# The sums of a softmax, in the last group of a gated block: from VectorE's reductions to products on TensorE

## The chip, the cores and the metric

The kernel runs on one core of a Trainium2 chip. The metric is the device time of one execution in microseconds (us); of several executions the median is taken. A profile is of one execution, whose own time is given with it.

## What is computed

Two gated layers on `x` (16 sequences of 128 tokens, 128 features), with a context of 120 rows a sequence. Cut to what matters:

```python
x = x + tanh(g_xattn[0]) * L0_xattn(layernorm(x), ctx_1024, ...)
x = x + tanh(g_ffn[0])   * L0_ffn(layernorm(x), ...)
x = x + tanh(g_xattn[1]) * L1_xattn(layernorm(x), ctx_1024, ...)
x = x + tanh(g_ffn[1])   * L1_ffn(layernorm(x), ...)
```

The second attention (`L1_xattn`) is the one that changes:

```python
STRIDE_LIST = [1, 2, 4, 8, 1, 2, 4, 8, 1, 2, 4, 8, 1, 2, 4, 8]
for h in range(16):
    s = STRIDE_LIST[h]
    K_h = K[:, h, ::s, :]
    V_h = V[:, h, ::s, :]
    scores = einsum('btd,bsd->bts', Q[:, h], K_h) * scale
    attn = softmax(scores, axis=-1)
    head_outs.append(einsum('bts,bsd->btd', attn, V_h))
out = stack(head_outs, axis=2).reshape(B, T, D_MODEL)
return out @ Wo.T + bo
```

Head h sees every s-th context row: 120, 60, 30 or 15 keys. For two sets of 8 heads (a half) that makes 2 x 225 = 450 columns of scores a token.

## The kernel before, in words

The 16 sequences go in four groups of four. Each engine has a program of its own, written from one list of steps (`steps`, `end_steps`, `tail_steps`): a step has a name, and each engine that has a function of that name issues it there. Semaphores order the engines; each PSUM bank has a "full" and a "moved" count (`wait_full`, `wait_moved`, `wait_free`), and `wait_all_moved` waits for the last moves of several tiles. While group t is in the second half of the block (the `b_` steps), group t+1 is in the first half (the `a_` steps). The last group has nothing beside its second half; this stretch is the tail, and `tail_steps` sets its order. In the tail `b_warm` steps issue products on TensorE whose results nobody reads.

The second attention of one sequence b, by steps:

- `b_scores` (TensorE, L1483): 128 tokens x 450 scores for each of two halves, into a pair of banks; VectorE takes the maximum by head (L956).
- `b_shift` (VectorE, L970): scores minus maximum, into `p1` (in the tail, odd sequences into `p1_more`).
- `b_exp` (ScalarE, L1195): the exponential in place.
- `b_probs`: TensorE turns the probabilities (8 transposes, L1258), so that keys lie on partitions; in the tail ScalarE copies both halves from the banks into `p1T` (L1200). VectorE adds up the probabilities over the keys of each head, four reductions over 2 x 2 heads each, into `sums` (L980).
- `b_mix` (TensorE, L1502): 8 products of the values `vd` with `p1T`, by half and block of keys; the mix of two sequences lies in one bank (bank 7 for half 0 of the group, bank 4 for half 1). ScalarE copies it out once both are there (L1207).
- `b_merge` (L987, L990): VectorE takes the reciprocal of the sums, TensorE turns the mix back, and VectorE multiplies. `b_merge_turn`, `b_out1`, `b_ln4_stats`, `b_ln4`, `b_turn4` follow: the output product (L1530), the residual (L859) and the next layer norm.

`vd` holds the values by block of keys: block k = 0 and 1 is head 0 and head 4 of the half with all 120 rows, block 2 the two heads with 60 rows each, block 3 the four heads with 30 and 15 rows. `mask_b3` and `mask_b4` are 0/1 masks that say which row of block 2 and 3 belongs to which head.

The set-up of the constants runs on GpSimd at the start (`a_setup`, L609 to L674), one operation after the other: `step` lets the next one start when the one before has ended. `a_xb` (L692) follows: it adds the bias to x of group 0, and the sync engine loads x and the context of group 1 into the same buffers once that is done (`load_a`).

Of the kernel before, what the change touches and what calls it, by code (L numbers as in the profile page):

```python
# [15 lines left out]
P = 128  # L16
# [5 lines left out]
def gated_layers(nc, x, ctx_rows, g_xattn, g_ffn, ln_l_w, ln_l_b, ln_c_w, ln_c_b, wq0, wkv0, wo0, bo0,  # L22
# [36 lines left out]
    with es:  # L59
        def sb(name, shape, dt=F32):  # L60
            return es.enter_context(nc.sbuf_tensor(name, shape, dt))
# [10 lines left out]
        head_mask = sb("head_mask", [P, 2, HALF])  # L72
        mask_b3 = sb("mask_b3", [P, 2, 2, DH1])
        mask_b4 = sb("mask_b4", [P, 2, 2, 2, DH1])
        exp_sel = sb("exp_sel", [P, EB // 4, P], F16)
        part_scale = sb("part_scale", [P, 1])
        iota_i = sb("iota_i", [P, E], I32)
# [198 lines left out]
        def in_tail(t):  # L276
            return t == G - 1
# [112 lines left out]
        def wait(eng, name, t, k):  # L390

            wait_at_least(eng, sems[name], t * per[name] + k)
# [81 lines left out]
        def tail_steps():  # L474

            yield from [*[("b_g2", i) for i in range(UNITS // 2)], ("b_warm", 3, 2), ("b_down2",),
                        ("b_ln3_stats",), ("b_k1",), ("b_v1", 0), ("b_ln3",), ("b_warm", 15, 2), ("b_turn3",), ("b_v1", 1), ("b_v1", 2), ("b_kmask",), ("b_q1",), ("b_v1", 3),
                        ("b_warm", 2, 2)]
            yield from [("b_scores", 0), ("b_shift", 0), ("b_exp", 0), ("b_scores", 1), ("b_shift", 1), ("b_exp", 1)]
            yield from [("b_warm", 11, 7), ("b_probs", 0), ("b_scores", 2), ("b_warm", 3, 7), ("b_mix", 0), ("b_shift", 2), ("b_probs", 1), ("b_exp", 2), ("b_scores", 3), ("b_mix", 1)]  # L480
            yield from [("b_merge", 0), ("b_shift", 3), ("b_merge_turn", 0), ("b_probs", 2), ("b_exp", 3), ("b_out1", 0), ("b_ln4_stats", 0)]
            yield from [("b_warm", 1, 4), ("b_mix", 2), ("b_probs", 3), ("b_ln4", 0), ("b_warm", 3, 3), ("b_mix", 3), ("b_turn4", 0), ("b_merge", 1)]
            yield from [("b_warm", 6, 3), ("b_gate", 0)]
            first, second = (half_steps(u) for u in range(2))
            yield from first[0:2]
            yield ("b_merge_turn", 1)
            yield from [("b_gate_turn", 0), *first[2:4]]
            yield from [("b_out1", 1), ("b_ln4_stats", 1), ("b_gate_pick", 0), *first[4:9], ("b_ln4", 1), *first[9:13]]
            yield from [("b_bc", 0, 0), ("b_scale", 0, 0), ("b_scale", 1, 0), ("b_turn4", 1), ("b_scale", 2, 0), ("b_scale", 3, 0)]
            yield from [("b_down4", EB + j, 0) for j in range(SB)]  # L490
            yield from [("b_gate", 1), *second[0:2], ("b_down4", 0, 0), ("b_gate_turn", 1), *second[2:4], ("b_down4", 1, 0), ("b_bc", 1, 0)]
            for i in range(4):
                yield from [("b_scale", 4 + i, 0), *second[4 + i:5 + i], ("b_down4", 2 + i, 0)]
            yield from [("b_gate_pick", 1), *second[8:11], ("b_down4", 6, 0), ("b_down4", 7, 0), *second[11:13], ("b_out", 0), *second[13:]]
            yield ("b_bc", 0, 1)
            yield from [("b_scale", j, 1) for j in range(4)]
            yield from [("b_down4", EB + j, 1) for j in range(SB)]
            yield from [("b_down4", 0, 1), ("b_down4", 1, 1), ("b_bc", 1, 1)]
            for i in range(4):
                yield from [("b_scale", 4 + i, 1), ("b_down4", 2 + i, 1)]  # L500
            yield from [("b_down4", 6, 1), ("b_down4", 7, 1), ("b_out", 1)]
# [87 lines left out]
        def _(pool):  # L589
            def step(ins):  # L590

                ins.then_inc(s_pool, 1)
                pool_steps[0] += 1
                pool.wait_ge(s_pool, pool_steps[0])

            def select(view, pattern, base, mult, op, fill):
                step(pool.affine_select(out=view, in_=view, compare_op=op, fill=fill, base=base,
                                        pattern=pattern, channel_multiplier=mult))
# [9 lines left out]
            def a_setup(t):  # L608
# [11 lines left out]
                pool.memset(mask_b4[:], 1.0)  # L620
                pool.memset(exp_sel32[:], 0.0)
                pool.memset(row_block, 1.0)
                step(pool.memset(disp[:], 0.0))
                pool.sem_inc(s_zero, 1)
                select(of_seq[:], [[-4, 32]], 0, 1, ALU.is_ge, 0.0)
# [27 lines left out]
                for i in range(2):  # L653
                    m4 = mask_b4[:, :, :, i, :]
                    k, first = KEYS[2 + i], [0, 2 * KEYS[2]][i]
                    select(m4, [[0, 2], [-k, 2], [0, DH1]], -first, 1, ALU.is_ge, 0.0)
                    select(m4, [[0, 2], [k, 2], [0, DH1]], first + k - 1, -1, ALU.is_ge, 0.0)

                e4 = exp_sel32[:].rearrange("p g (s n) -> p g s n", s=2)
                for r in range(4):  # L660
# [88 lines left out]
        def _(dve):  # L749
# [209 lines left out]
            def b_shift(t, b):  # L959
                s, dst = scores1(t, b), p1_of(t, b)  # L960
                if in_tail(t) and b == 1:
                    dve.memset(p1_more[:, :, KHALF:], 0.0)
                wait(dve, "max_ready", t, b + 1)
                before = b - 1 if in_tail(t) else b
                if before > 0:
                    wait(dve, "sums_ready", t, before)
                    if in_tail(t):
                        wait_full(dve, ("p1T", before - 1, 1), t)
                for i in range(4):
                    last = dve.tensor_tensor(by_keys(dst[:], i), by_keys(s, i),  # L970
                                             by_heads(mx[:], i).unsqueeze(3).broadcast_to([P, 2, 2, KEYS[i]]), ALU.subtract)
                last.then_inc(sems["shifted"], 1)

            def b_probs(t, b):
                wait(dve, "p1_ready", t, b + 1)
                if not in_tail(t):
                    wait_full(dve, ("p1T", b, 1), t)
                    dve.tensor_copy(p1T_of(t)[:, 1, :], bank(("p1T", b, 1), t)[0:S]).then_inc(moved_of(("p1T", b, 1), t), 1)
                for i in range(4):
                    last = dve.tensor_reduce(by_heads(sums[:, b], i), by_keys(p1_of(t, b)[:], i), AX.X, ALU.add)  # L980
                last.then_inc(sems["sums_ready"], 1)

            def b_merge(t, u=None):
                n, g, name = tok_of(u), group_of(u), of("mix_n", u)
                heads = len(seqs(u)) * H1
                wait(dve, "sums_ready", t, g.stop)
                dve.reciprocal(rsum[:, g], sums[:, g]).then_inc(sems["rsum_ready"], 1)  # L987
                dve.wait_ge(sems["rsum_ready"], t + 1 + later(u))
                wait_full(dve, name, t)
                dve.tensor_tensor(mix_n_of(t)[:, n].rearrange("p (a c) -> p a c", c=DH1),  # L990
                                        bank(name, t)[:, 0:n.stop - n.start].rearrange("p (a c) -> p a c", c=DH1),
                                        rsum[:, g].rearrange("p b h -> p (b h)").unsqueeze(2).broadcast_to([P, heads, DH1]),
                                        ALU.mult).then_inc(moved_of(name, t), 1)
# [254 lines left out]
        def _(pe):  # L1248
# [237 lines left out]
            def b_probs(t, b):  # L1486
                wait(pe, "p1_ready", t, b + 1)
                for h in range(2):
# [2 lines left out]
                        last = turn(bank(("p1T", b, h), t)[0:S, k * N:(k + 1) * N], p1_of(t, b)[:, h, k * S:(k + 1) * S])  # L1491
                    last.then_inc(full_of(("p1T", b, h), t), 1)

            def b_mix(t, b):
                u = b // 2 if in_tail(t) else None
                name, i = of("mix", u), b - seqs(u)[0]
                if i == 0:
                    wait_free(pe, name, t)
                wait_all_moved(pe, [("p1T", b, h) for h in range(2)] + [("v1", j) for j in range(GB) if b == 0], t)
                for k in range(KBLK):  # L1500
                    for h in range(2):
                        last = pe.matmul(bank(name, t)[64 * h:64 * h + 64, i * N:(i + 1) * N], vd[:, b, k, h, :],  # L1502
                                         p1T_of(t)[:, h, k * N:(k + 1) * N], start=(k == 0), stop=(k == KBLK - 1))
                if b == seqs(u)[-1]:
                    last.then_inc(full_of(name, t), 1)
# [90 lines left out]
            def b_warm(t, n, k):  # L1596

                for i in range(n):
# [3 lines left out]
            run(pe, {"b_warm": b_warm, "a_late": a_late, "n_turn": n_turn, "a_q": a_q, "a_k": a_k, "a_v": a_v, "a_scores": a_scores, "a_den":  # L1602
                     a_den, "a_av": a_av, "a_spread": a_spread, "a_wo": a_wo, "a_turn2": a_turn2, "a_s2": a_s2, "b_g2": b_g2,
                     "b_down2": b_down2, "a_c3": a_c3, "b_k1": b_k1, "b_turn3": b_turn3, "b_q1": b_q1, "b_v1": b_v1, "b_scores":
                     b_scores, "b_probs": b_probs, "b_mix": b_mix, "b_merge": b_merge, "b_merge_turn": b_merge_turn, "b_out1":
                     b_out1, "b_turn4": b_turn4, "b_gate": b_gate, "b_gate_turn": b_gate_turn, "b_up4": b_up4, "b_dT": b_dT,
                     "b_bc": b_bc, "b_down4": b_down4})

# [29 lines left out]
```

## Time and profile before

| | |
|---|---|
| median of 3 executions | 434.08 us (432.41 to 434.56) |
| profiled execution | 434.07 us |
| its span, first to last instruction | 432.3 us |
| mean granted clock of TensorE | 0.984 |
| busy: TensorE products, weight loads | 385.1 us, 311.3 us |
| busy: VectorE, ScalarE, GpSimd | 292.6, 227.6, 86.4 us |

The page gives each engine's busy time. A matmul's weight load has rows of its own (PEld), beside the matmuls (PE); the ends of matmuls are modelled, so the distance from start to start tells more than a duration. A product of f32 has two rows (x2) for each instruction of the program, a transpose one. The chain that ended last is followed back from the last instruction, at each step to what released it.

### The profile page before, as it was taken

What the parts mean: (1) busy time and instruction counts of PE and PEld (TensorE: products, weight loads), DVE (VectorE), ACT (ScalarE), POOL (GpSimd) and SP (SyncE); (2) the same over time, 40 slices, a digit from 0 to 9 for tenths busy, and PEclk for the clock granted to TensorE, in tenths of its full rate; (3) what the DMA queues carried; (4) which work ended last, traced back from release to release, by engine and by line L of the source; (5) the groups of instructions that cost most, each with busy time, mean ns of one, the idle gap of its engine ahead of it and who ended that gap; (6) DMA issues with size and microseconds to landing.
All of it is one profiled execution on the core that took longest, in us unless ns stands there. A gap on an engine that the chain in (4) does not pass through costs nothing.

```text
span 432.3 us, 9104 instructions
## 1 busy us (share of the span) xinstructions
PE 385.1 (89%) x3564; PEld 311.3 (72%) x3564; DVE 292.6 (68%) x923; ACT 227.6 (53%) x400; POOL 86.4 (20%) x178
## 2 busy tenths in 40 slices
PE   0699879589999999999999999999999999988786
PEld 0487668467787778877777778877877787756676
DVE  3734655457787968775878769667669685588654
ACT  2547341594666427766655257945664265235531
POOL 4874200404020023121200105040000231400100
PEclk9999899689999999999999999999999999999999
DMA  6811000200000000110000000000000000000000
GB/s 193 217 42 50 2 3 0 71 0 1 2 3 2 2 1 24 29 44 2 2 2 2 2 0 24 26 0 2 2 3 2 0 3 24 2 0 2 1 2 26
DMA packets 16722, 8.77 MB, mean 20 GB/s; under 512 B 4760, under 2 KB 16424, under 8 KB 16552
## 3 DMA queue, kind: packets, MB, share of 16 engines
q1 hardware_dynamic: 16680, 8.19, 6.9%
q8 instruction: 29, 0.48, 0.4%
q14 instruction: 13, 0.11, 0.1%
HBM read 7.14 MB, written 1.05 MB: 19 GB/s over the span
## 4 chain that ended last, share of the span: by engine, by line
PE 61%; DVE 17%; POOL 8%; ACT 6%; issue 5%; DMA 1%; SPq 0%; POOLq 0%; DVEq 0%
PE ps L1591 8%; PE ps L1251 7%; PE ps L1258 7%; PE ps L1255 6%; PE ps L1252 6%; PE ps L1342 5%; PE ps L1395 4%; PE ps L1371 4%; PE ps L1502 3%; DVE b_nrm L884 3%; PE ps L1483 3%; PE ps L1359 3%; ACT probs L1139 2%; POOL b_rs L699 2%; DVE xs L859 2%
## 5 line engine op out<-in xcount | busy, mean ns | idle before, releaser
L697 POOL TENSOR_TENSOR b_rs<-b_mv,eps 128x4 f32<-128x4 f32 (+1 forms) x13 | 2.6, 200 | 243.3 <-DVE b_mv L878 243.3
L1145 ACT COPY qT<-ps 128x512 f32<-128x512 f32 x32 | 18.7, 585 | 44.8 <-PE ps L1371 44.8
L836 DVE TENSOR_SCALAR probs<-probs 120x512 f32<-120x512 f32 x64 | 25.9, 424 | 23.3 <-ACT probs L1139 21.5
L1591 PE MATMUL ps<-down_w,hid 128*128 128x128 f32 x320 | 40.2, 278 | 0.0
L1591 PEld LDWEIGHTS ps<-down_w,hid 128*128 128x128 f32 x320 | 37.7, 191 | 1.7 <-issue 0.7
L1139 ACT ACTIVATE probs<-ps 120x512 f32<-120x512 f32 x64 | 33.2, 598 | 3.3 <-PE ps L1342 3.3
L1231 ACT ACTIVATE hid<-ps 128x512 f32<-128x512 f32 (+1 forms) x50 | 25.4, 512 | 15.4 <-PE ps L1255 13.6
L1371 PEld LDWEIGHTS ps<-probs,v 120*64 120x64 f32 x512 | 28.5, 139 | 6.9 <-issue 6.9
L1395 PE MATMUL ps<-wo_s,qT 128*128 128x128 f32 x256 | 32.0, 279 | 0.6 <-DVE qT L855 0.6
L1342 PE MATMUL ps<-qT,kT 64*120 64x128 f32 x512 | 32.2, 275 | 0.0
L1371 PE MATMUL ps<-probs,v 120*64 120x128 f32 x512 | 32.1, 279 | 0.0
L1395 PEld LDWEIGHTS ps<-wo_s,qT 128*128 128x128 f32 x256 | 29.7, 192 | 2.7 <-DVE qT L855 1.5
L1342 PEld LDWEIGHTS ps<-qT,kT 64*120 64x120 f32 x512 | 29.1, 180 | 3.5 <-issue 2.1
L956 DVE TENSOR_REDUCE mx<-ps 128x4 f32<-128x480 f32 (+1 forms) x64 | 20.7, 386 | 15.5 <-PE ps L1483 15.4
L1151 ACT CAST xt_hi<-ps 128x512 fp32r<-128x512 f32 (+1 forms) x13 | 7.1, 548 | 33.2 <-PE ps L1258 33.2
L1359 PE MATMUL ps<-probs,den_sel 120*32 120x128 f32 x512 | 19.0, 285 | 5.6 <-DVE probs L836 5.6
L855 DVE TENSOR_TENSOR qT<-ps,qT 128x512 f32<-128x512 f32 x32 | 20.2, 684 | 5.0 <-PE ps L1384 4.9
L1065 DVE TENSOR_TENSOR hid<-ps,hid 128x512 f32<-128x512 f32 (+1 forms) x40 | 20.8, 574 | 3.4 <-PE ps L1582 3.3
L1159 ACT ACTIVATE hid<-ps,up_c,fcol 128x512 f32<-128x512 f32 x24 | 16.5, 781 | 10.1 <-PE ps L1255 10.1
L1135 ACT COPY v<-ps 120x512 f32<-120x512 f32 x32 | 18.0, 612 | 6.7 <-PE ps L1255 6.2
L1359 PEld LDWEIGHTS ps<-probs,den_sel 120*32 120x32 f32 x512 | 13.3, 113 | 11.4 <-DVE probs L836 10.6
L884 DVE TENSOR_SCALAR b_nrm<-xs,b_mv,b_rs 128x128 f32<-128x128 f32 x48 | 17.9, 433 | 2.2 <-POOL b_rs L699 2.0
(268 smaller groups left out, 930.2 us busy)
## 6 DMA issues: line engine op xcount, KB each, us to landing
c_in<-in_ctx_dram SPq DMA_DIRECT2D x8, 240.0 KB, 3.2
x_in<-in_x_dram SPq DMA_DIRECT2D x4, 256.0 KB, 2.6
kT<-in_L_xattn_Wkv_dram SPq DMA_DIRECT2D x1, 1024.0 KB, 8.6
hid<-in_L_ffn_w_dram SPq DMA_DIRECT2D x2, 512.0 KB, 5.1
out_dram<-xs SPq DMA_DIRECT2D x3, 256.0 KB, 2.3
kT<-in_L_xattn_Wq_dram SPq DMA_DIRECT2D x1, 512.0 KB, 6.5
wo_s<-in_L_xattn_Wo_dram SPq DMA_DIRECT2D x1, 512.0 KB, 7.0
hid<-in_L_ffn_sfc_dram SPq DMA_DIRECT2D x3, 128.0 KB, 4.8
```

The costliest lines, as they stand in the source:

```text
L836: dve.tensor_scalar(probs[:, c], probs[:, c], EXP_LOW, EXP_HIGH, ALU.max, ALU.min).then_inc(sems["p_ready"], 1)
L884: last = dve.tensor_scalar(b_nrm[:, b, :], src[:, b, :], b_mv[:, b, 0:1], b_rs[:, b:b + 1], ALU.subtract, ALU.mult)
L1139: act.activation(probs[:, c], bank(("s", b, c))[0:S].rearrange("p (i n) -> p i n", i=4), ACT.Exp, scale=DH ** -0.5).then_inc(moved_of(("s" ...
L1251: pe.matmul(dst, hi, rhi, start=True, stop=False)
L1252: pe.matmul(dst, lo, rhi, start=False, stop=False)
L1255: return pe.matmul(dst, hi, rlo, start=False, stop=True)
L1258: return pe.transpose(dst, src, ident[0:rows, 0:rows])
L1342: last = pe.matmul(bank(("s", b, c + s))[0:S, i * N:(i + 1) * N], kT[r, pair, rows], qT[r, pair, b * N:(b + 1) * N], start=True, stop=True)
L1359: last = pe.matmul(bank("den")[32 * j:32 * j + 32, 0:N], den_sel[0:S, b, r, :], p_of(4 * r + j), start=(b == 0 and r == 0), stop=(b == GB ...
L1371: last = pe.matmul(bank(("av", b, i))[64 * s:64 * s + 64, a * N:(a + 1) * N], v0[:, b % 2, h * DH:(h + 1) * DH], p_of(h), start=True, stop ...
L1395: last = pe.matmul(bank("wo")[:, b * D:(b + 1) * D], qT[:, i, b * N:(b + 1) * N], wo0_s[:, i, :], start=(i == 0 and b == 0), stop=(i == PA ...
L1591: last = pe.matmul(bank(name, t)[:, j * D:(j + 1) * D], hid[:, i, b * N:(b + 1) * N], down_w[:, i, :], start=(i == EB and j == 0), stop=(i ...
```

## The change

In the tail the sums over keys no longer come from VectorE. A new step `b_sums` on TensorE, ahead of each `b_mix`, multiplies the turned probabilities (as weights, 120 x 128) with a 0/1 matrix `one_sel` of 8 columns a block: column j of a half is 1 where the row belongs to head j. The result, 128 tokens x 8 heads a half, goes into columns 256 to 287 of the bank of the mix. `b_merge` takes the reciprocal from there, once the mix was copied. The other groups keep the reductions. GpSimd makes `one_sel` in the set-up.

```diff
+        one_sel = sb("one_sel", [P, KBLK, HALF])
...
-            yield from [("b_warm", 11, 7), ("b_probs", 0), ("b_scores", 2), ("b_warm", 3, 7), ("b_mix", 0), ("b_shift", 2), ("b_probs", 1), ("b_exp", 2), ("b_scores", 3), ("b_mix", 1)]
+            yield from [("b_warm", 11, 7), ("b_probs", 0), ("b_scores", 2), ("b_warm", 3, 7), ("b_sums", 0), ("b_mix", 0), ("b_shift", 2), ("b_probs", 1), ("b_exp", 2), ("b_scores", 3), ("b_sums", 1), ("b_mix", 1)]
             yield from [("b_merge", 0), ("b_shift", 3), ("b_merge_turn", 0), ("b_probs", 2), ("b_exp", 3), ("b_out1", 0), ("b_ln4_stats", 0)]
-            yield from [("b_warm", 1, 4), ("b_mix", 2), ("b_probs", 3), ("b_ln4", 0), ("b_warm", 3, 3), ("b_mix", 3), ("b_turn4", 0), ("b_merge", 1)]
+            yield from [("b_warm", 1, 4), ("b_sums", 2), ("b_mix", 2), ("b_probs", 3), ("b_ln4", 0), ("b_warm", 3, 3), ("b_sums", 3), ("b_mix", 3), ("b_turn4", 0), ("b_merge", 1)]
...
+                pool.memset(one_sel[:], 0.0)
...
+                for k in range(2):
+                    step(pool.memset(one_sel[:, k, 4 * k:4 * k + 1], 1.0))
+                sel = one_sel[:].rearrange("p k (j i) -> p k j i", i=4)
+                step(pool.tensor_copy(sel[:, 2, :, 1:2], mask_b3[:, 0, :, 0:1]))
+                step(pool.tensor_copy(sel[:, 3, :, 2:4], mask_b4[:, 0, :, :, 0]))
...
                 if before > 0:
-                    wait(dve, "sums_ready", t, before)
                     if in_tail(t):
                         wait_full(dve, ("p1T", before - 1, 1), t)
+                    else:
+                        wait(dve, "sums_ready", t, before)
...
             def b_probs(t, b):
+                if in_tail(t):
+                    return
                 wait(dve, "p1_ready", t, b + 1)
...
-                wait(dve, "sums_ready", t, g.stop)
-                dve.reciprocal(rsum[:, g], sums[:, g]).then_inc(sems["rsum_ready"], 1)
+                if u is None:
+                    wait(dve, "sums_ready", t, g.stop)
+                    total = sums[:, g]
+                else:
+                    wait_moved(dve, of("mix", u), t)
+                    total = bank(of("mix", u), t)[:, 2 * N:2 * N + 2 * H1].rearrange("p (b h) -> p b h", b=2)
+                dve.reciprocal(rsum[:, g], total).then_inc(sems["rsum_ready"], 1)
...
+            def b_sums(t, b):
+                name = of("mix", b // 2)
+                wait_free(pe, name, t)
+                wait_all_moved(pe, [("p1T", b, h) for h in range(2)], t)
+                for h in range(2):
+                    for k in range(KBLK):
+                        at = 2 * N + (b % 2) * H1 + h * HALF
+                        pe.matmul(bank(name, t)[:, at:at + HALF], p1T_of(t)[:, h, k * N:(k + 1) * N], one_sel[0:S, k, :],
+                                  start=(k == 0), stop=(k == KBLK - 1))
```

How the instructions move. On TensorE in the tail, from the scores of sequence 2 to the first transpose of the merge (`v` is the buffer that holds `p1T` in the tail, `kT` the one that holds q and the mix); before:

```order
L1483 MATMUL ps<-kT 128x450 [waits shifted]
L1483 MATMUL ps<-kT 128x450
L1599 MATMUL ps<-up_hi 128x512 x3
L1502 MATMUL ps<-v,vd 64x128 [waits bank3_moved,bank1_moved,bank4_moved,bank0_moved,bank7_moved]
L1502 MATMUL ps<-v,vd 64x128 x7
L1258 MATMUL ps<-ident,probs 120x128 [waits bank0_moved,p1_ready]
```

and with the change (line numbers move by 15 to 25):

```order
L1498 MATMUL ps<-kT 128x450
L1624 MATMUL ps<-up_hi 128x512 x3
L1516 MATMUL ps<-one_sel,v 128x8 [waits bank1_moved,bank0_moved,bank7_moved]
L1516 MATMUL ps<-one_sel,v 128x8 x7
L1527 MATMUL ps<-v,vd 64x128 [waits bank3_moved,bank1_moved,bank4_moved,bank0_moved,bank7_moved]
L1527 MATMUL ps<-v,vd 64x128 x7
L1273 MATMUL ps<-ident,probs 120x128 [waits bank0_moved,p1_ready]
```

Eight products stand between the filler and the mix of sequence 0; they wait for the two copies of `p1T` (banks 0 and 1), as the mix does. The same stands ahead of the mix of sequences 1, 2 and 3.

On VectorE in the tail, from the maxima of sequence 3 back to the sums of sequence 1; before:

```order
L970 TENSOR_TENSOR p<-ps,mx 128x2x30
L980 TENSOR_REDUCE sums<-probs 128x4 [waits p1_ready]
L980 TENSOR_REDUCE sums<-probs 128x4 x3
L956 TENSOR_REDUCE mx<-ps 128x4 [waits shifted,s1_done]
L956 TENSOR_REDUCE mx<-ps 128x4 x3
L987 RECIPROCAL rsum<-sums 128x32 [waits sums_ready]
L990 TENSOR_TENSOR kT<-ps,rsum 128x256 [waits bank5_full,rsum_ready]
L970 TENSOR_TENSOR probs<-ps,mx 128x2x240 [waits bank1_full,sums_ready,max_ready]
```

and with the change:

```order
L979 TENSOR_TENSOR p<-ps,mx 128x2x30
L964 TENSOR_REDUCE mx<-ps 128x4 [waits shifted,s1_done]
L964 TENSOR_REDUCE mx<-ps 128x4 x3
L1002 RECIPROCAL rsum<-ps 128x32 [waits bank7_moved]
L1005 TENSOR_TENSOR kT<-ps,rsum 128x256 [waits bank5_full,rsum_ready]
L979 TENSOR_TENSOR probs<-ps,mx 128x2x240 [waits bank1_full,max_ready]
```

The four reductions are gone (in the tail four times), the reciprocal reads PSUM and waits for ScalarE's copy of the mix (bank 7).

On GpSimd in the set-up (`mask_b` are the masks, `xs` the buffer in which the next constant is made); with the change:

```order
L598 AFFINE_SELECT mask_b<-mask_b 128x4x8 [waits pool_step] x4
L662 MEMSET one_sel 128x1 [waits pool_step] x2
L664 COPY one_sel<-mask_b 128x2 [waits pool_step]
L665 COPY one_sel<-mask_b 128x2x2 [waits pool_step]
L598 AFFINE_SELECT xs<-xs 128x256 [waits pool_step] x8
```

Before, the selects on `xs` stood right behind those on `mask_b`; four small operations, each behind the end of the one before, are new there.

## Rows read from the trace of the kernel before

**Rows 1.** The page, busy us of each engine, share of the span, instructions.

```profile
PE 385.1 (89%) x3564; PEld 311.3 (72%) x3564; DVE 292.6 (68%) x923; ACT 227.6 (53%) x400; POOL 86.4 (20%) x178
```

**Rows 2.** The chain that ended last, 361 to 400: start us, us, what.

```profile
361.17 3.57 PE ps L1591 x32
...
388.25 1.09 PE ps L1502 x16
389.34 1.02 PE ps L1258 x8
390.36 0.96 PE ps L1483 x4
391.32 1.02 PE ps L1502 x16
...
398.92 1.11 PE ps L1502 x16
400.05 0.37 ACT kT L1207
```

**Rows 3.** Timeline of VectorE, 386 to 398: start us, us, what, idle before it.

```profile
386.00 1.26 DVE L980 TENSOR_REDUCE sums<-p 128x4 f32<-128x480 f32 x4
...
392.57 0.34 DVE L987 RECIPROCAL rsum<-sums 128x32 f32<-128x32 f32 x1
393.38 0.42 DVE L990 TENSOR_TENSOR kT<-ps,rsum 128x256 f32<-128x256 f32 x1 [0.46 <-PE ps L1258]
...
397.29 1.24 DVE L980 TENSOR_REDUCE sums<-probs 128x4 f32<-128x480 f32 x4
```

**Rows 4.** Timeline of ScalarE, 386 to 393.

```profile
386.12 0.96 ACT L1195 ACTIVATE probs<-probs 128x900 f32<-128x900 f32 x1 [1.76 <-DVE probs L970]
386.98 1.05 ACT L1200 COPY v<-ps 120x512 f32<-120x512 f32 x2
...
392.39 0.37 ACT L1207 COPY kT<-ps 128x256 f32<-128x256 f32 x1 [0.50 <-PE ps L1502]
```

**Rows 5.** Timeline of TensorE: the transposes of the merge of half 0.

```profile
392.86 0.41 PE L1258 MATMUL ps<-ident,kT 128*128 128x128 f32 x2 [0.52 <-issue]
```

**Rows 6.** Groups by line and shape: count, busy us, mean ns of one.

```profile
L1359 PE MATMUL ps<-probs,den_sel 120*32 120x128 f32 x512 | 19.0, 285 | 5.6 <-DVE probs L836 5.6
...
L1591 PEld LDWEIGHTS ps<-down_w,hid 128*128 128x128 f32 x320 | 37.7, 191 | 1.7 <-issue 0.7 <-DVE hid L1065 0.5
...
L1359 PEld LDWEIGHTS ps<-probs,den_sel 120*32 120x32 f32 x512 | 13.3, 113 | 11.4 <-DVE probs L836 10.6 <-issue 0.7
...
L1502 PEld LDWEIGHTS ps<-v,vd 120*64 120x64 f32 x64 | 3.5, 136 | 2.9 <-issue 2.2 <-ACT v L1200 0.7
```

**Rows 7.** The chain that ended last, in the set-up, 37 to 47.

```profile
37.12 1.29 POOL xb L692
...
38.87 3.15 DMA c_in<-in_ctx_dram
...
42.25 1.43 DVE a_stat L791 x7
...
45.06 1.93 PE ps L1359 x32
```

**Rows 8.** Timeline of GpSimd in the set-up.

```profile
14.60 0.23 POOL L619 MEMSET mask_b<- 128x32 f32 x1
14.66 0.24 POOL L620 MEMSET mask_b<- 128x64 f32 x1
...
18.66 1.06 POOL L634 TENSOR_TENSOR low_row<-low_row,of_seq 128x1 f32<-128x1 f32 x1
...
35.09 0.20 POOL L669 CAST iota_f<-iota_i 128x16 f32<-128x16 int32 x1
35.34 0.40 POOL L670 CAST exp_sel<-xs 128x256 f16<-128x256 f32 x1
```

**Rows 9.** Busy us of each engine by stretch (x instructions), then clock, DMA, GB/s.

```profile
41.20:44.60 3.40, 1.18 (x6) 0.59 (x4) 2.52 (x19) 1.80 (x4) 0.16 (x1) 1.00 0.07 19
44.60:48.10 3.50, 3.04 (x44) 2.52 (x46) 2.28 (x9) 0.00 (x0) 2.11 (x3) 0.54 0.00 0
...
392.00:397.00 5.00, 3.76 (x41) 2.86 (x35) 4.50 (x17) 2.73 (x5) 0.00 (x0) 1.00 0.00 0
```

More of the change, by code:

```diff
@@ L974, in b_probs @@
             def b_probs(t, b):
+                if in_tail(t):
+                    return
                 wait(dve, "p1_ready", t, b + 1)
-                if not in_tail(t):
-                    wait_full(dve, ("p1T", b, 1), t)
-                    dve.tensor_copy(p1T_of(t)[:, 1, :], bank(("p1T", b, 1), t)[0:S]).then_inc(moved_of(("p1T", b, 1), t), 1)
+                wait_full(dve, ("p1T", b, 1), t)
+                dve.tensor_copy(p1T_of(t)[:, 1, :], bank(("p1T", b, 1), t)[0:S]).then_inc(moved_of(("p1T", b, 1), t), 1)
                 for i in range(4):
@@ L1604, in _ @@
                      "b_down2": b_down2, "a_c3": a_c3, "b_k1": b_k1, "b_turn3": b_turn3, "b_q1": b_q1, "b_v1": b_v1, "b_scores":
-                     b_scores, "b_probs": b_probs, "b_mix": b_mix, "b_merge": b_merge, "b_merge_turn": b_merge_turn, "b_out1":
+                     b_scores, "b_probs": b_probs, "b_sums": b_sums, "b_mix": b_mix, "b_merge": b_merge, "b_merge_turn": b_merge_turn, "b_out1":
                      b_out1, "b_turn4": b_turn4, "b_gate": b_gate, "b_gate_turn": b_gate_turn, "b_up4": b_up4, "b_dT": b_dT,
```

## The prediction

> **What bounds the kernel now.** I read the page's busy shares first, then the chain that ended last in order of time, then the timelines of the engines around the tail's attention, and last the start of the program.
>
> TensorE is busy for 89% of the span, VectorE for 68% [rows 1]. So the end is mostly TensorE's, but shares say nothing of one stage. The stage is the tail's second attention, at 380 to 400 us. The chain there [rows 2] goes over TensorE in one unbroken piece: the mix of sequence 0 at 388.25, the transposes of sequence 1 (L1258), the scores of sequence 3 (L1483), the mix of sequence 1, each starting where the one before ended. Later it takes the mix of sequence 3 at 398.92, then ScalarE's copy at 400.05 and all that follows. The reader should see that no row of the sums over keys (L980) stands in it.
>
> The sums do fill VectorE: four groups, the first at 386.00 for 1.26 us, the last at 397.29 for 1.24 us [rows 3]. What ends the wait before the first mix is something else. The mix reads p1T, which ScalarE copies out of the bank at 386.98 to 388.03 [rows 4], behind the exponential of sequence 1 (386.12); that exponential waits for the shift of sequence 1, which stands ahead of the first sum on VectorE. The other place where VectorE releases TensorE here is the product of the merge at 393.38; its idle of 0.46 us before that was ended by TensorE's transposes (L1258) [rows 3], so a VectorE that is free earlier would only wait longer.
>
> A second place counts: the set-up. GpSimd builds the constants one after another, and only then adds the bias to the first x (L692, 37.12 to 38.41), which frees the buffer for the load of the second group. The chain goes through it [rows 7]: GpSimd's addition, the load that lands at 42.02, VectorE's statistics, and TensorE's denominators at 45.06. In 41.2 to 44.6 TensorE is busy 1.18 of 3.40 us [rows 9]. Whatever is added to GpSimd's set-up comes out at the end, one for one.
>
> **The parts.**
>
> *Sums taken off VectorE*: four groups, 4 x 1.26 = 5.0 us of VectorE. What lies behind each moves up: the maxima of sequence 2 can start when the scores of sequence 2 are there, some 0.7 us earlier, and the residual of half 0 when its product is there. Neither is in the chain: the exponential of sequence 2 stands on ScalarE behind the copies of sequence 1, and those come from TensorE; the residual feeds a layer norm that TensorE turns only after the mix of sequence 3. I take 0. The bounds are 0 and 5.0 us of gain.
>
> *Sums put on TensorE*: each `b_sums` has 8 products of f32. The mix also has 8 products in the program and x16 in the profile [rows 2]: two passes each, every pass with its own weight load. So 16 passes a group, 64 in all. A pass loads 120 x 128 of p1T as weights and then streams 8 columns of one_sel. No row of before has so few columns after such a load. The weight loads price it [rows 6]: 191 ns for 128 columns, 136 for 64, 113 for 32. From 64 to 128 columns a load grows by 55 ns, 0.86 ns a column, so about 110 ns of a 128-column load is the loading itself and some 80 ns a fixed latency that overlaps. Full-width f32 passes in a row confirm the pace: 32 passes of L1591 in 3.57 us, 112 ns each [rows 2]. There the 128 streamed columns take about as long as the load, so the row alone cannot say which of the two sets it; but the load does not shrink with the columns streamed. I take 112 ns: 16 x 0.112 = 1.79 us, and 0.1 us for the step from one group to the next (the 8 transposes at 389.34 take 1.02 us, against 8 x 0.112 = 0.90). A group is 1.9 us. The lower bound of a pass is the narrow one, L1359: 19.0 us over 512 passes, 37 ns [rows 6], a group of 0.6 us. The upper bound is loads that don't overlap at all, 191 ns, a group of 3.1 us.
>
> What of it lies beside other work? TensorE's idle stretches here come after the mix (ScalarE's copy at 392.39 [rows 4], then VectorE's product), but the new groups stand ahead of the mix and wait for the same copies as the mix. The fillers (`b_warm`) ran before those copies are done. So all four groups push what is behind them: the mix, the transposes, the scores and maxima of sequence 3, the merge. 4 x 1.9 = 7.6 us.
>
> *The reciprocal* now waits for ScalarE's copy of the mix and reads the bank. Behind it VectorE holds the merge's product and the shift of sequence 3. Before, that product waited for transposes that themselves wait for the same copy: the copy ends at 392.76 [rows 4], the transposes run 392.86 to 393.27 [rows 5], the product starts at 393.38. The reciprocal, 0.34 us [rows 3], fits between 392.8 and 393.2. I take 0; without that cover it would cost 2 x 0.34 us. The waits for `sums_ready` in the tail's shifts go away; behind them the same shifts now wait for the scores.
>
> *Set-up*: one more memset in the row of memsets, 0.06 us (14.60 to 14.66 [rows 8]), and four stepped operations of a few columns. A stepped one of 16 columns starts at 35.09 and the next at 35.34: 0.25 us each, 1.0 us. Upper bound 1.06 us each (L634, in a stretch where such a step was slow [rows 8]), 4.2 us; lower 0.5 us for all. None of it is hidden [rows 7]: 1.06 us.
>
> **The sum.** The profiled execution took 434.07 us, as the median of the runs shown, 434.08. 434.07 + 0 + 7.6 + 1.06 = **442.7 us**, slower by 2.0%.
>
> **Rivals.**
>
> *A. The short passes are cheap.* If a load hides behind what came before it, a pass costs as the narrow ones do, 37 ns [rows 6]: four groups of 0.6 are 2.4 us, and 434.07 + 2.4 + 1.06 = 437.5. For it: those passes do run at that pace. Against: their loads are 32 columns wide, and load time follows width in the same rows. The Trainium skill, "TensorEngine Tiling (Array Packing)", section "Instruction Overhead", has a rule of this kind: a matmul with one column takes as long as one with 60, about 60 cycles, whatever the load. By that page alone 64 passes would be an estimated 1.6 us. Chance 0.10.
>
> *B. The clock falls.* TensorE was granted 1.2 GHz (0.54 in the row) at 44.6 to 48.1, after the stretch in which it was busy 1.18 of 3.40 us; the tail runs at 2.4 GHz throughout, with 3.76 of 5.00 us busy at 392 to 397 [rows 9]. The new groups mostly load weights and stream little. If the clock falls around 396, then sums 2, mix 2, transposes 3, sums 3 and mix 3 (1.9 + 1.1 + 1.0 + 1.9 + 1.1 = 7.0 us) take up to twice as long: 442.7 + 3.5 to 7.0, that is 446 to 450, taken as 448. The Trainium skill, "TensorE: Matmul & The Clock Gate", section "A second HAM failure mode: psum-queue depth-cycling", tells of frequent small idle stretches between groups of matmuls that make the clock go to and fro. No row of the tail shows it so far. Chance 0.12.
>
> *C. VectorE was the bound after all, so it is not slower.* The place is the row of maxima, shifts and sums at 381 to 398, where VectorE hardly rests. If all 5.0 us came off the chain and the new groups cost the lower bound, 434.07 - 5.0 + 2.4 + 1.06 = 432.5, no change that counts. It decides once a group costs under (5.0 - 1.06)/4 = 1.0 us, 62 ns a pass. Against it: the chain shows no sum [rows 2], and the load rows say 110. Chance 0.05, of which 0.02 for clearly faster.
>
> *D. The set-up steps are slow*, 1.06 us each: 434.07 + 7.6 + 4.3 = 446.0. Chance 0.04. That the sums stay on VectorE in the tail is no rival: the order shows the four groups gone.
>
> **How the numbers follow.** Forecast 0.69, its own range 440.5 to 444.5 (passes of 95 to 125 ns). To keep no more than 2 in 10 out I go down to 438.5, halfway into A, and up to 447.0, into B and over D. Slower by over 0.5% (2.2 us; about what a measurement of this kernel can tell from no change): the forecast, A, B and D, 0.95, less a little for a pass cheaper than A's: 0.94. Within 0.5%: 0.04. Faster: 0.02.
>
> **What would show it.** In the new profile: four groups x16 of the new line, each 1.8 to 1.9 us from its first pass to the mix, in the chain; weight loads of about 182 to 190 ns at a pace of 110; the scores of sequence 3 some 1.9 us and the mix of sequence 3 some 7.6 us later against the first mix; VectorE idle where the sums were; the reciprocal ending before the merge's transposes; GpSimd's L692 addition about 1 us later, and TensorE's denominators with it. Groups near 0.6 us mean A, a granted clock under 1.00 after 390 us means B. The prediction would be wrong if the mix groups kept their distance, that is if something other than TensorE's queue set the time between them.

## The result, and the profile after

| | before | changed |
|---|---|---|
| median | 433.85 us (432.41 to 434.56, 4 runs) | 446.56 us (444.41 to 446.91, 4 runs) |
| profiled execution | 434.07 us | 446.91 us |
| its span | 432.3 us | 445.2 us |
| mean granted clock | 0.984 | 0.969 |

The changed kernel is slower: ratio 1.0287, 95% interval 1.0244 to 1.033, or 12.7 us. Of all executions below, one of the run "Set-up behind the bias" took 631.82 us at a mean granted clock of 0.569 and is left out of its numbers. The page after, busy time of each engine, answers to [rows 1]:

```profile
PE 398.5 (90%) x3628; PEld 323.6 (73%) x3628; DVE 288.8 (65%) x907; ACT 227.8 (51%) x400; POOL 86.0 (19%) x183
```

TensorE has 64 more rows of products (two passes for each of 32 instructions) and 13.4 us more of busy time; VectorE has 16 reductions fewer and 3.8 us less. 64 passes at the price of the prediction would be 7.6 us, so some 6 us of TensorE's extra time are not the new passes themselves.

The chain that ended last shows where they are (start us, us, what). L1516 is the new line, L1527 the mix, L1273 the transposes, L1498 the scores, L1555 the output product. It answers to [rows 2]:

```profile
389.07 1.92 PE ps L1516 x16
391.00 1.78 PE ps L1527 x16
392.77 1.88 PE ps L1273 x8
394.65 0.96 PE ps L1498 x4
395.61 1.88 PE ps L1516 x16
397.49 1.46 PE ps L1527 x16
...
399.47 0.68 PE ps L1273 x2
...
400.72 2.40 PE ps L1273 x10
403.11 0.85 PE ps L1555 x4
...
404.39 1.92 PE ps L1516 x16
406.31 1.02 PE ps L1527 x16
...
409.17 1.92 PE ps L1516 x16
411.10 1.42 PE ps L1527 x16
```

Read it twice. First the new groups: 1.92, 1.88, 1.92 and 1.92 us, 7.64 in all. Then the old work, which has become longer without having changed: the mix of sequence 0 takes 1.78 us where it took 1.09, the transposes behind it 1.88 instead of 1.02. Between 406.31 and 407.33 the mix takes 1.02 us as before. Longer pieces without idle time between them point to a clock, not to a wait. The same places by stretch (busy us of PE, PEld, DVE, ACT and POOL with their instructions, then the granted clock) answer to [rows 9]:

```profile
391.10:394.50 3.40, 3.40 (x24) 2.82 (x22) 0.00 (x0) 0.59 (x1) 0.00 (x0) 0.50 0.00 0
394.50:397.90 3.40, 3.40 (x29) 2.64 (x30) 1.29 (x4) 1.44 (x2) 0.00 (x0) 1.00 0.03 5
397.90:404.80 6.90, 5.80 (x33) 4.98 (x30) 2.74 (x9) 2.87 (x5) 0.00 (x0) 0.51 0.00 0
404.80:411.60 6.80, 6.68 (x67) 6.02 (x68) 1.06 (x7) 1.07 (x2) 0.90 (x2) 1.00 0.00 0
411.60:415.00 3.40, 3.40 (x18) 2.53 (x15) 0.27 (x1) 2.12 (x4) 0.00 (x0) 0.50 0.00 0
```

TensorE was granted 1.2 GHz (0.50, 0.51) in 3.4 + 6.9 + 3.4 = 13.7 us of the tail. Each of the three stretches begins 0.1 to 0.5 us behind the end of a group of the new passes (391.0, 397.5, 411.1). Only behind the third group, at 406.3, is there none. This is the profiled execution; the mean clocks of the four are 0.969 (this one), 0.973, 0.973 and 0.980, and the last took 444.41 us. So how long the clock is low differs from execution to execution.

VectorE's timeline around the merge of half 0 answers to [rows 3]:

```profile
395.66 1.29 DVE L964 TENSOR_REDUCE mx<-ps 128x4 f32<-128x480 f32 x4 [5.65 <-PE ps L1498]
399.40 0.36 DVE L1002 RECIPROCAL rsum<-ps 128x32 f32<-128x32 f32 x1 [2.46 <-ACT kT L1222]
400.24 0.42 DVE L1005 TENSOR_TENSOR kT<-ps,rsum 128x256 f32<-128x256 f32 x1 [0.48 <-PE ps L1273]
```

VectorE is now idle for 5.65 us ahead of the maxima of sequence 3, where it was full. The reciprocal waits for ScalarE's copy, as said, and is done at 399.76; the product starts at 400.24 and waits for TensorE's transposes, not for it.

In the set-up the chain, in order of time, answers to [rows 7]:

```profile
37.38 1.29 POOL xb L700
...
39.12 3.44 DMA c_in<-in_ctx_dram
...
42.80 1.43 DVE a_stat L799 x7
...
45.61 0.65 PE ps L1374 x16
```

And GpSimd's timeline with the stepped operations of `one_sel` answers to [rows 8]:

```profile
27.61 0.26 POOL L662 MEMSET one_sel<- 128x1 f32 x2
27.93 0.19 POOL L664 COPY one_sel<-mask_b 128x2 f32<-128x2 f32 x1
28.17 0.19 POOL L665 COPY one_sel<-mask_b 128x4 f32<-128x4 f32 x1
28.51 4.88 POOL L598 TENSOR_SCALAR_AFFINE_SELECT xs<-xs 128x256 f32<-128x256 f32 x10
```

The four take 0.90 us (27.61 to 28.51), but not all of it is new time. Before, GpSimd had a pause in front of the select on `xs`:

```profile
28.27 5.06 POOL L597 TENSOR_SCALAR_AFFINE_SELECT xs<-xs 128x256 f32<-128x256 f32 x10 [0.50 <-POOL mask_b L597]
```

The select started 0.50 us behind the end of the masks, and now starts 0.96 us behind it (27.55 to 28.51): 0.46 us more. The addition of the bias comes only 0.26 us later than before (37.38 against 37.12), TensorE's denominators 0.55 us later (45.61 against 45.06; the load took 3.44 us instead of 3.15), and the first group of the tail starts 0.82 us behind the place of the first mix (389.07 against 388.25).

**Where the 12.9 us of the two spans lie.** The mix of sequence 3 ended at 398.92 + 1.11 = 400.03 and now ends at 411.10 + 1.42 = 412.52, 12.49 us later. Of these 0.82 came from ahead of the tail and 7.64 are the four groups; 4.03 are left. The pieces that ran at 1.2 GHz, against their time at 2.4 (from [rows 2, 5] or from the experiment "Wide columns" below): the mix of sequence 0 +0.69, transposes +0.86, the mix of sequence 1 +0.44, the merge's transposes +0.26, the ten transposes at 400.72 +1.09, the output product +0.40, the mix of sequence 3 +0.31. That sums to 4.05, against 4.03. So the 12.49 us are accounted for; the last 0.4 us come behind the mix of sequence 3.

### The profile page after: what moved, and what is told of

Its sections match the earlier page's. It is cut to its first block, busy times and chain, and to the rows that moved or that the text cites. A ratio compares the mean times of both kernels' runs of the same rounds, so it can differ in the third digit from the quotient of the medians.

```text
span 445.2 us, 9225 instructions
## 1 busy us (share of the span) xinstructions
PE 398.5 (90%) x3628; PEld 323.6 (73%) x3628; DVE 288.8 (65%) x907; ACT 227.8 (51%) x400; POOL 86.0 (19%) x183
## 4 chain that ended last, share of the span: by engine, by line
PE 62%; DVE 17%; POOL 8%; ACT 6%; issue 4%; DMA 2%; SPq 0%; POOLq 0%; DVEq 0%
PE ps L1616 7%; PE ps L1273 7%; PE ps L1266 7%; PE ps L1270 6%; PE ps L1267 6%; PE ps L1357 5%; PE ps L1410 4%; PE ps L1386 4%; PE ps L1527 3%; DVE b_nrm L892 3%; PE ps L1498 3%; PE ps L1374 3%; ACT probs L1154 2%; PE ps L1516 2%; DMA c_in<-in_ctx_dram 2%
## 5 line engine op out<-in xcount | busy, mean ns | idle before, releaser
L1374 PEld LDWEIGHTS ps<-probs,den_sel 120*32 120x32 f32 x512 | 12.9, 110 | 11.2 <-DVE probs L844 10.5
```

Source lines behind the costliest of these rows:

```text
L1374: last = pe.matmul(bank("den")[32 * j:32 * j + 32, 0:N], den_sel[0:S, b, r, :], p_of(4 * r + j), start=(b == 0 and r == 0), stop=(b == GB ...
```

## The experiments

### Sums left out

Theory: VectorE's reductions were off the chain, and to take them away gains nothing. Rival C: they set the pace.

```diff
...
             def b_probs(t, b):
+                if in_tail(t):
+                    return
                 wait(dve, "p1_ready", t, b + 1)
...
+                if u is None:
+                    wait(dve, "sums_ready", t, g.stop)
+                    total = sums[:, g]
+                else:
+                    wait_moved(dve, of("mix", u), t)
+                    total = sums[:, g]
...
```

> The kernel before without any sums over keys in the last group: neither VectorE's reductions nor products on TensorE, no one_sel; the reciprocal takes what the group before left in sums, so the softmax of the last group is divided by the wrong sums. Theory: the reductions were not on the chain, so 433.9 us, within 0.5 us of the kernel before. Rival (VectorE was the bound): up to 5.0 us faster, 429 us.

Measured: 434.16 us (12 runs), ratio 1.0003 (0.9975 to 1.0032). The first and the last mix in its chain:

```profile
387.60 1.09 PE ps L1509 x16
...
398.27 1.11 PE ps L1509 x16
```

They stand 10.67 us apart, as in [rows 2] (388.25 and 398.92). VectorE lost its four groups of 1.26 us [rows 3], and the distance is the same to the hundredth. Rival C falls: what the change takes off VectorE was worth nothing here.

### Set-up alone

Theory: the five new operations on GpSimd cost what they take, about 1 us.

```diff
...
+                pool.memset(one_sel[:], 0.0)
...
+                for k in range(2):
+                    step(pool.memset(one_sel[:, k, 4 * k:4 * k + 1], 1.0))
+                sel = one_sel[:].rearrange("p k (j i) -> p k j i", i=4)
+                step(pool.tensor_copy(sel[:, 2, :, 1:2], mask_b3[:, 0, :, 0:1]))
+                step(pool.tensor_copy(sel[:, 3, :, 2:4], mask_b4[:, 0, :, :, 0]))
```

> The kernel before, with the five new GpSimd operations of the set-up alone (one_sel is made and nobody reads it). Theory: the set-up lies on the chain one for one, 1.06 us as predicted, or about 0.5 us if the select on xs that follows had a pause of 0.5 us in front of it anyway: 434.3 to 434.9 us. Rival: the load of the second group hides it, 433.9 us. TensorE's granted clock in the tail stays 1.00.

Measured: 436.1 us (434.79 to 438.05, 12 runs) against 434.0, ratio 1.0057 (1.0036 to 1.0079). That is 2.1 us, more than expected. Seven of the runs, with a mean clock of 0.983 or 0.984, took 434.79 to 436.19; five with 0.980 took 436.91 to 438.05. The kernel before has 0.980 in only two of its 23 executions (437.01 and 437.41 us), and 0.988, which no execution here reached, in ten. Compared at the same mean clock, 0.983 to 0.984, the medians are 435.34 us here (7 executions) and 434.01 before (11), 1.3 us apart. By that estimate the rest of the 2.1 us is that a lower clock came more often. The profiled execution (437.95) is one with 0.980. Its stretches:

```profile
42.15:45.55 3.40, 0.90 (x4) 0.36 (x2) 2.45 (x18) 1.52 (x4) 0.09 (x1) 1.00 0.03 8
45.55:48.95 3.40, 2.86 (x42) 2.35 (x44) 2.18 (x8) 0.00 (x0) 2.19 (x3) 0.50 0.00 0
48.95:52.38 3.43, 3.43 (x34) 3.10 (x32) 1.12 (x5) 1.17 (x2) 0.00 (x0) 0.50 0.00 0
...
414.20:417.60 3.40, 3.40 (x17) 2.79 (x17) 1.91 (x6) 0.63 (x2) 0.00 (x0) 0.50 0.00 0
```

TensorE waits for the second group's data and then runs at 1.2 GHz for 6.8 us, where in [rows 9] it was 3.5; there is one more such stretch at 414. This is the lower clock of the execution, but the runs do not show that the delay by GpSimd made it. TensorE's denominators begin at 46.09 here, and at 46.05 in the kernel of "Fillers behind each group", where the stretch at 1.2 GHz behind them is 3.4 us. Nor is all of the delay GpSimd's: of the 1.03 us against before (46.09 against 45.06) 0.45 are the bias (37.57 against 37.12) and 0.57 a longer load (3.72 against 3.15).

### Set-up behind the bias

The same operations, moved behind the addition of the bias (`a_xb` of group 0), where the load no longer waits for them.

```diff
...
                 pool.tensor_tensor(xb[:], x_in[:], group(bo0_b), ALU.add).then_inc(sems["xb_ready"], 1)
+                if t == 0:
+                    step(pool.memset(one_sel[:], 0.0))
+                    for k in range(2):
+                        step(pool.memset(one_sel[:, k, 4 * k:4 * k + 1], 1.0))
...
```

> The kernel before, with the five new GpSimd operations alone, but behind the addition of the bias to the first x. Theory: 434.0 us, within 0.5 us of the kernel before, where the same operations in front of the addition gave 436.1. Rival (their cost in front was chance, or comes from elsewhere): 436 us again.

Measured: 434.76 us (median of 11) against 434.32, ratio 1.0013 (0.9986 to 1.004). No difference from before can be told. The operations are the same, so this points to their place ahead of the bias, and not to their work, as what costs. The two intervals just overlap, so it is not shown beyond doubt.

### Wide columns: 64 instead of 8

Theory: a pass is paid by its weight load, so 64 streamed columns take no longer than 8; and if it is the 8 columns that let the clock fall, it stays up now. The weights and their number are unchanged; 56 of the 64 columns are zeros.

```diff
+        SEL = 64
-        one_sel = sb("one_sel", [P, KBLK, HALF])
+        one_sel = sb("one_sel", [P, KBLK, SEL])
...
-                        at = 2 * N + (b % 2) * H1 + h * HALF
-                        pe.matmul(bank(name, t)[:, at:at + HALF], p1T_of(t)[:, h, k * N:(k + 1) * N], one_sel[0:S, k, :],
+                        at = 2 * N + (2 * (b % 2) + h) * SEL
+                        pe.matmul(bank(name, t)[:, at:at + SEL], p1T_of(t)[:, h, k * N:(k + 1) * N], one_sel[0:S, k, :],
```

> The changed kernel with one_sel widened from 8 to 64 columns a block (the other 56 are 0): the same 64 weight loads, eight times the streamed columns. Theory (the weight load sets the pace; the clock fell because these passes stream so little): a group still takes 1.9 us, the granted clock stays 1.00 after 390 us, and the time is 433.9 + 7.7 + 0.5 to 1.0 = 442.1 to 442.6 us. Rival 1 (the columns set the pace): a group takes over 2.5 us. Rival 2 (the clock falls because the tail waits otherwise): the same falls as in the changed kernel, 446 us.

Measured: 442.87 us (440.74 to 444.12, 6 runs), ratio 1.0207 (1.0173 to 1.0241), 3.7 us less than the changed kernel. Its chain (lines are one higher than in the changed kernel: L1517 the sums, L1528 the mix, L1274 the transposes, L1556 the output product):

```profile
389.11 1.97 PE ps L1517 x16
391.08 1.02 PE ps L1528 x16
392.11 1.02 PE ps L1274 x8
...
394.08 1.93 PE ps L1517 x16
396.01 1.02 PE ps L1528 x16
...
398.55 1.31 PE ps L1274 x10
399.86 0.45 PE ps L1556 x4
...
407.48 1.05 PE ps L1528 x16
```

Eight times the columns and the groups take 1.93 to 1.97 us, against 1.88 to 1.92. What stands behind them has its old time again. From the mix of sequence 0 to that of sequence 3 it is 16.40 us, 5.73 more than before, three groups at 1.91. In the changed kernel this distance is 20.10 us (391.00 to 411.10); the 3.70 us between the two are the clock. The stretch with the first group, first of the changed kernel, then of this one:

```profile
387.70:391.10 3.40, 2.58 (x23) 2.15 (x23) 2.28 (x8) 1.23 (x3) 0.00 (x0) 1.00 0.00 0
```

```profile
387.70:391.10 3.40, 2.58 (x21) 2.10 (x21) 2.33 (x8) 1.27 (x3) 0.00 (x0) 1.00 0.00 0
391.10:394.50 3.40, 3.40 (x32) 2.40 (x33) 0.37 (x1) 1.78 (x3) 0.00 (x0) 1.00 0.00 0
```

The busy time is the same 2.58 us, and so is the idle time. Behind it the changed kernel gets 0.50 and this one 1.00. Only the number of streamed columns differs. The other executions fit: the six of this kernel have mean clocks of 0.985 to 0.988, the four of the changed one 0.969 to 0.980.

### Fillers behind each group

The changed kernel, with three fillers of 512 columns whose results nobody reads between each group and its mix.

```diff
-            yield from [..., ("b_sums", 0), ("b_mix", 0), ...]
+            yield from [..., ("b_sums", 0), ("b_warm", 3, 4), ("b_mix", 0), ...]
...
```

> The changed kernel with three products of 512 columns, read by nobody, behind each group of sums (4 x 0.70 us on TensorE's queue ahead of the mix). Theory (the clock fell because the sums stream little): the clock stays 1.00 or falls for less, 442.3 + 2.8 = 445 us, so no slower than the changed kernel although 2.8 us were added. Rival (the falls have another cause): the same falls, 446.6 + 2.8 = 449.4 us.

Measured: 447.26 us (446.89 to 450.1, 4 runs), ratio 1.0328 (1.0283 to 1.0373), 0.7 us above the changed kernel. Its stretches, and two steps of its chain:

```profile
391.50:394.90 3.40, 3.40 (x21) 2.31 (x21) 0.00 (x0) 0.00 (x0) 0.00 (x0) 0.50 0.00 0
394.90:398.30 3.40, 3.40 (x27) 2.58 (x25) 1.29 (x4) 1.93 (x3) 0.00 (x0) 1.00 0.02 5
398.30:405.00 6.70, 5.46 (x48) 4.31 (x48) 3.13 (x12) 2.74 (x5) 0.00 (x0) 1.00 0.00 0
```

```profile
389.50 1.92 PE ps L1516 x16
391.42 1.30 PE ps L1624 x3
```

One stretch at 1.2 GHz is left of three. It begins right behind the first group, as the first filler does (391.5 and 391.42), so the fillers did not prevent it, and they cost 1.30 us there themselves. Behind the other groups the clock stays. What the clock gave back the fillers used up.

### Half the weight columns

Theory: a pass takes as long as its weights have columns. Rival: each pass has a fixed price. The products here load 64 tokens instead of 128.

```diff
-                        pe.matmul(bank(name, t)[:, at:at + HALF], p1T_of(t)[:, h, k * N:(k + 1) * N], one_sel[0:S, k, :],
+                        pe.matmul(bank(name, t)[0:64, at:at + HALF], p1T_of(t)[:, h, k * N:k * N + 64], one_sel[0:S, k, :],
```

> The changed kernel with 64 instead of 128 tokens as weights of each product of b_sums: the sums of tokens 64 to 127 are left out. As many passes, as many streamed columns, weight loads half as wide. Theory (a pass takes what its weight load takes): a group of 16 passes takes 1.0 to 1.1 us in place of 1.92. Rival (a fixed cost of each pass): 1.9 us still. The time: 446.6 - 4 x 0.85 = 443 us, if the clock falls as it did.

Measured: 439.65 us (439.26 to 441.26, 4 runs) against 434.32, ratio 1.0145 (1.0105 to 1.0184). Its chain, here and at the second group:

```profile
389.93 1.01 PE ps L1516 x15
390.94 0.98 PE ps L1527 x16
...
393.90 0.97 PE ps L1516 x15
394.87 0.98 PE ps L1527 x16
```

A group takes 0.97 to 1.01 us instead of 1.92: half the columns, half the time, 61 to 63 ns a pass against 118 to 120 (x15: the sixteenth pass is shown under the first row of the mix). A fixed price would have left it at 1.9. The granted clock is 1.00 from 388 to 412 in this profile, and the mix takes 0.98 us: behind groups of half the length with the same 8 columns it did not fall in the tail. The 443 us expected had counted on the falls.

### Wide columns, set-up behind the bias

Both remedies together: the least that this idea was brought to.

```diff
...
-                pool.memset(one_sel[:], 0.0)
...
                 pool.tensor_tensor(xb[:], x_in[:], group(bo0_b), ALU.add).then_inc(sems["xb_ready"], 1)
+                if t == 0:
+                    step(pool.memset(one_sel[:], 0.0))
...
```

> The 64-column variant with one_sel made behind GpSimd's addition of the bias to the first x, no longer in front of it. Theory (the set-up in front of the addition costs about 2 us, the four groups 7.7 us): 434.0 + 7.7 = 441.7 us, 1 to 2 us under the 64-column variant's 442.87. Rival (the place of the set-up is of no account): 442.9 us.

Measured: 441.66 us (439.87 to 443.56, 6 runs), ratio 1.019 (1.0158 to 1.0223), 7.3 us above before. Clock and set-up are out, and what stays is about the four groups (7.64 in the changed kernel). By itself the move of the set-up can't be told from this: the interval overlaps that of wide columns alone.

### Before, with later constants

What the set-up experiments point to: the kernel before, with nothing of the change, but with some 7 us of constants (`exp_sel`, `part_scale`, `iota_f`) made behind the addition of the bias.

```diff
-                e4 = exp_sel32[:].rearrange("p g (s n) -> p g s n", s=2)
-                for r in range(4):
...
                 pool.tensor_tensor(xb[:], x_in[:], group(bo0_b), ALU.add).then_inc(sems["xb_ready"], 1)
+                if t == 0:
+                    e4 = exp_sel32[:].rearrange("p g (s n) -> p g s n", s=2)
+                    for r in range(4):
...
```

> The kernel before, with the part of the set-up from the selects on xs to exp_sel (about 7.5 us of GpSimd) moved behind the addition of the bias to the first x. Theory (the set-up lies on the chain): the load of the second group starts some 7 us earlier, TensorE's idle of 2.68 us at 42.4 to 45.1 goes and with it the fall of the clock behind it: 2.7 to 4.5 us faster, 429.5 to 431.3 us. Rival (something else ends that idle next, ScalarE's exponentials or VectorE's queue): under 1 us, 433 to 434 us.

Measured: 430.2 us (429.05 to 431.55, 6 runs), ratio 0.9913 (0.9882 to 0.9944): faster than both kernels. On GpSimd the bias is added at 29.11 instead of 37.12:

```profile
29.11 1.29 POOL L680 TENSOR_TENSOR xb<-x_in,bo_b 128x512 f32<-128x512 f32 x1
```

TensorE's stretch at the place of the wait before:

```profile
42.80:46.20 3.40, 3.40 (x73) 2.98 (x74) 2.37 (x9) 1.66 (x4) 0.27 (x1) 1.00 0.00 0
```

TensorE no longer waits here, and the clock no longer falls; in [rows 9] it was busy 1.18 of 3.40 us and then ran at 0.54.

## Where the prediction held and which step failed

The sign, and the mechanism and the size of the groups, came out as written. The time lies outside the forecast's own range of 440.5 to 444.5, and 0.44 us under the upper end of the full range, 447.0. That end had been drawn up into rival B, so that the time lies inside owes more to this margin than to the sum.

**The step that failed** is the one behind the choice of the forecast over rival B: "the tail runs at 2.4 GHz throughout". It was read from a row of the kernel without the new passes [rows 9], and the sum then carried it over to the kernel with them. The prediction had written that the groups "mostly load weights and stream little", and still gave a fall 0.12. The clock fell in three places, for 13.7 us, and this cost 3.7 us (against wide columns) to 4.0 us (added up piece by piece). That is the difference between the forecast and the result: 442.7 + 4.0 = 446.7, and 446.56 was measured; with 64 columns, where the clock stayed up in the tail, it was 442.87. B had priced 3.5 to 7.0 and taken 448; it had one fall around 396 in mind, and there were three shorter ones, of which one began at 391.1.

B's other leg, the Trainium skill's "TensorE: Matmul & The Clock Gate", section "A second HAM failure mode: psum-queue depth-cycling", puts a clock that goes to and fro down to small idle stretches between groups of matmuls. Here the idle time was 0.82 us in front of the first group with 8 columns and with 64 alike, and only with 8 did the clock fall; these runs show the going to and fro, but idle time of that size did not bring it about by itself.

**Sums off VectorE, taken as 0**: right. Without any sums the time is 434.16 against 434.0, and the tail's distance is the same 10.67 us.

**Sums on TensorE, 4 x 1.9**: right in size and in mechanism. The groups took 1.88 to 1.92, and half the weight columns halved it. So rival A falls. The Trainium skill's "TensorEngine Tiling (Array Packing)", section "Instruction Overhead", says: "A matmul with free_dim=1 has same latency as free_dim=60". The prediction read this as about 60 cycles whatever the load, an estimated 1.6 us for all; the trace agrees that 8 and 64 streamed columns cost nearly the same (within 0.05 us a group), but it has 7.64 us, and the measurement decides.

**The reciprocal, taken as 0**: right; it ends 0.48 us ahead of the product that reads it, which waits for transposes.

**Set-up, 1.06 us**: the four stepped operations took 0.90 us as sized, but "one for one" did not hold. About half of it fell into a pause that GpSimd had there before, and 0.46 us was new. In the profiled execution the bias came 0.26 us later and the tail 0.82 us, a longer load included; alone, over 12 runs, the set-up made 2.1 us, of which 1.3 at the same mean clock. The prediction had no term for the clock there, though the fall behind TensorE's wait was in its own rows. Rival D (1.06 us an operation) falls, since they took 0.2 to 0.3.

**What would show it**: this part held a slip. It put the scores of sequence 3 at 1.9 us and the mix of sequence 3 at 7.6 us later "against the first mix". The first group stands ahead of that mix, so only three groups lie between the two mixes (5.7 us), and none between the first mix and these scores. Measured from mix to mix it was 9.43 us later, of which 5.72 are groups; the scores came 1.54 us later against the mix, all of it clock.

Open stays why the third group, alone of the four, was not followed by a fall, why the low clock lasts longer in some executions than in others, and why the set-up alone had a lower mean clock more often.

## What to carry to other kernels

Work that an engine does off the chain gains nothing by leaving it, and on the engine that bounds the stage it costs in full: price a product with few columns by its weight load (118 to 120 ns for 128 columns of f32, twice per instruction here), not by its columns. When passes that stream little are put into a dense stretch of TensorE, read the granted clock of the stretch behind them in the new profile, since a clock that was 1.00 before says nothing of the new stream; unchanged groups that grow longer with no idle time are the sign. And look at what GpSimd builds ahead of the first loads: putting off some 7 us of constants gave 0.9% here.

## What the runs showed of the hardware that was not expected

- 16 passes with 120 x 128 weights take 1.88 to 1.92 us with 8 streamed columns and 1.93 to 1.97 with 64: eight times the columns for 0.05 us.
- TensorE was busy 2.58 of 3.40 us in both kernels around the first group, with weight loads of 2.15 and 2.10 us; behind it the one with 8 columns was granted 1.2 GHz and the one with 64 columns 2.4 GHz. A busy TensorE in the profile does not say which clock comes next.
- Behind the same wait of TensorE the stretch at 1.2 GHz was 6.8 us in the profiled execution of the set-up alone and 3.4 us in that of the fillers, with the work behind the wait beginning at 46.09 and 46.05 us. The length of the delay does not tell the length of the stretch.
- The same kernel got mean clocks of 0.969 to 0.980 in four executions, which took 446.91 to 444.41 us.
